# Grouped attention: the order of two pieces of GpSimd's work at a batch's border

### Which function is being tuned?

```
scale = 1.0 / math.sqrt(HEAD_DIM)
scores = jnp.einsum('bghsd,bgtd->bghst', qh, kh) * scale
probs = jax.nn.softmax(scores, axis=-1)
out = jnp.einsum('bghst,bgtd->bghsd', probs, vh)
out = out.transpose(0, 3, 1, 2, 4).reshape(b, s, D_MODEL)
return out @ Wc.T + bc
```

### What does the change do?

At the first slot of batches 1, 2 and 3, GpSimd normalises the last head of the batch before it takes the low halves of the next head, and VectorE takes that head's reciprocal after the second of four maxima instead of after the third. Elsewhere the order stays.

```diff
@@ GpSimd
             for n in range(NH):
                 b, s, G, h = n // HEADS, n % HEADS, n // HPG, n % HPG
+                border = b and s == 0
+                if border:
+                    normalise(n - 1)
                 if 1 <= n and n + 1 < NH:
                     lower_exps(n + 1)
...
                 lows_of(wides(b, s))
-                for done in finished(n):
+                for done in finished(n) if not border else ():
                     normalise(done)
@@ VectorE, slot(n)
                     maxima(G + AHEAD, h, 0)
                     maxima(G + AHEAD, h, 1)
+                border = b and s == 0
+                if border:
+                    inverse(n - 1)
                 if settled(b, s) is not None:
                     hidden_lo(settled(b, s), len(SC) - 1)
...
                     maxima(G + AHEAD, h, 2)
-                for done in finished(n):
+                for done in finished(n) if not border else ():
                     inverse(done)
```

### What does the profiler show before the change?

One profiled execution on the slowest core, in us unless ns is written; L12 is line 12 of the kernel. 1 busy time (PEld: TensorE's weight loads), 2 busy tenths in 40 slices (PEclk: granted clock), 3 DMA queues, 4 the chain that ended last, 5 costly groups with the idle time before them and its releaser, 6 DMA issues. The chain is left out here.

```text
span 1250.3 us, 21811 instructions
## 1 busy us (share of the span) xinstructions
PE 1019.8 (82%) x7454; PEld 560.8 (45%) x7455; DVE 690.4 (55%) x1301; ACT 622.2 (50%) x1060; POOL 597.7 (48%) x586
## 2 busy tenths in 40 slices
PE   4660389999858989799989999989879999999910
PEld 2330144444424554555555555444345656555600
DVE  3999588888857875655665562356222222222225
ACT  1774468888746985776676556121113333332300
POOL 1100203332215995978687689544543240475155
PEclk9975599999957999899999999989899999999955
DMA  8303051111149910000000000413746352796258
GB/s 313 153 0 134 0 245 41 61 41 61 41 96 397 385 40 1 26 23 9 10 27 2 1 18 18 140 68 131 256 165 196 123 193 78 248 322 217 68 169 251
DMA packets 87575, 149.02 MB, mean 119 GB/s; under 512 B 23504, under 2 KB 41680, under 8 KB 86608
## 3 DMA queue, kind: packets, MB, share of 16 engines
q1 hardware_dynamic: 69184, 108.35, 24.9%
q10 hardware_dynamic: 13200, 22.95, 5.7%
q0 software_dynamic: 5120, 16.78, 4.2%
HBM read 92.20 MB, written 55.85 MB: 118 GB/s over the span
## 5 line engine op out<-in xcount | busy, mean ns | idle before, releaser
L1578 DVE TENSOR_REDUCE mid_mx<-mid_psM 128x1 f32<-128x512 f32 x256 | 167.8, 683 | 35.7 <-PE mid_psM L983 34.0
L1845 POOL TENSOR_TENSOR routed_place<-routed_place 128x3840 bf16<-128x3840 f32 (+1 forms) x22 | 106.2, 4841 | 163.0 <-DMA routed_place<-in_w2T 163.0
L1423 ACT ACTIVATE routed_place<-mid_psS 128x512 f32<-128x512 f32 x256 | 148.5, 601 | 67.0 <-PE mid_psS L994 66.0
L1288 POOL TENSOR_TENSOR routed_place<-routed_place 128x512 bf16<-128x512 f32 x161 | 167.4, 1069 | 10.3 <-ACT routed_place L1423 10.3
L551 PE MATMUL ffn_psG<-first_wgv,ffn_hqT 128*128 128x512 bf16 x512 | 118.5, 386 | 1.4 <-ACT ffn_hqT L607 1.4
L983 PE MATMUL mid_psM<-mid_KT,routed_place 96*128 96x512 bf16 x256 | 104.8, 411 | 11.9 <-DVE mid_mx L1578 8.1
L994 PE MATMUL mid_psS<-routed_place,mid_KT 98*128 98x512 bf16 x256 | 101.0, 398 | 4.0 <-ACT routed_place L1423 3.2
L2060 DVE TENSOR_TENSOR moe_hT<-moe_psH,moe_hT 128x256 bf16<-128x256 f32 x40 | 17.0, 425 | 145.5 <-ACT moe_hT L2017 145.5
L1960 PE MATMUL moe_psY<-routed_place,moe_hT 128*128 x360 | 88.3, 389 | 5.9 <-issue 3.3
L1940 PE MATMUL moe_psA<-routed_place,moe_xT 128*128 x480 | 81.8, 319 | 4.2 <-DVE moe_xT L2056 3.4
L1288 POOL TENSOR_TENSOR mid_E_lo<-routed_place 128x512 bf16<-128x512 f32 (+1 forms) x79 | 81.5, 1059 | 5.3 <-ACT routed_place L1423 5.3
(11 more groups left out here) (271 smaller groups left out, 2174.2 us busy)
## 6 DMA issues: line engine op xcount, KB each, us to landing
tokens_sorted<-mid_hT SPq DMA_DIRECT2D x12, 1024.0 KB, 14.1
routed_place<-in_w1T SPq DMA_DIRECT2D x16, 704.0 KB, 4.7
routed_place<-in_w3T SPq DMA_DIRECT2D x16, 704.0 KB, 6.7
routed_xin<-tokens_sorted ACTq DMA_DIRECT2D x40, 256.0 KB, 2.8
experts_out<-moe_y ACTq DMA_DIRECT2D x40, 256.0 KB, 3.3
first_raw<-in_w_gvT SPq DMA_DIRECT2D x4, 2048.0 KB, 14.9
experts_out<-mid_hT SPq DMA_DIRECT2D x8, 1024.0 KB, 14.2
routed_place<-in_w2T SPq DMA_DIRECT2D x16, 512.0 KB, 7.9
```

What stands on the lines that cost most here:

```text
L1288: pool.tensor_tensor(E_lo[n % 3][:, c0:c1], E[n % 3][:, c0:c1], E_hi[n % 3][:, c0:c1], ALU.subtract).then_inc(s_elp, 1)
L1423: act.activation(E[n % 3][:, j * CH:(j + 1) * CH], psS[q % 3][:], ACT.Exp, scale=HEAD_SCALE).then_inc(s_e, 1)
L1578: dve.tensor_reduce(mx[:, G % 2, h, i:i + 1], psM[n % 2][:], AX.X, ALU.max, negate=True).then_inc(s_mx, 1)
L1845: last = eng.tensor_tensor(r.wlo[:, slot, at], r.w[:, slot, at], r.whi[:, slot, at], ALU.subtract)
```

### How fast was the old version?

| | |
|---|---|
| time, median of 3 (lowest to highest) | 1251.07 us (1249.63 to 1251.19) |
| the profiled execution: its own time, its span | 1252.11 us, 1250.3 us |
| busy over the span: TensorE, VectorE, ScalarE, GpSimd | 1019.8, 690.4, 622.2, 597.7 us |
| 437 to 463 us (end of batch 0): TensorE, GpSimd busy of 26; granted clock | 23.94, 25.84; 1.00 |
| 463 to 500 us (batch 1 begins): TensorE, GpSimd busy of 37; granted clock | 31.20, 21.97; 0.91 |
| 500 to 560 us: TensorE, GpSimd busy of 60; granted clock | 52.23, 51.31; 0.89 |
| 560 to 640 us: TensorE, GpSimd busy of 80; granted clock | 74.06, 62.86; 0.98 |

### What was expected?

The prediction took TensorE, busy about nine tenths where the change acts, to set the pace. Shorter waits of 1.7, 0.7 and 0.7 us at the borders sum to 3.1 us saved, giving 1248.0 us, between 1246.0 and 1250.3.

### Did it help?

Change in run time: -0.51%.

The kernel after takes 1244.32 us, median of 12 (1241.49 to 1249.92), against 1250.19 us of before, also 12 (1246.81 to 1252.65): a ratio of 0.9949, 95% interval 0.9939 to 0.9960, or 5 to 8 us. A second comparison gave 0.9959 (0.9942 to 0.9976). The change saves about twice the 3.1 us that were forecast, and the time lies under the stated range.

The account below looks back on a forecast made before the run.

Parts of the forecast that it names:

- the sum of 3.1 us: Saving at the three borders from TensorE's turning starting earlier: 1.7 us at the first, 0.7 at the second, 0.7 at the third.
- the bound that 4.8 us: TensorE stands still at the three borders until the last head is normalised, 4.8 us in all, the most the change can remove.
- TensorE sets the pace at the borders, and a shorter wait moves all behind it: Where the change acts, TensorE is busy about nine tenths; what follows the borders waits for it and should move up with it.
- After normalising first, the next thing waited for is ScalarE's reading of `psU`: At the first border that reading ends at 465.19 us, so the turning moves from 466.95 to about 465.25, 1.7 us.
- GpSimd's lateness costs nothing: Next head's low halves end 0.4 us later at the first border, about 1.5 at the second; products needing them come later.
- The clock might fall for a few microseconds more, about 1254 us: Slower case: granted clock, 0.89 to 0.91 from 500 us on, falls longer under the new timing; chance of slower 0.07.

### Why was the prediction wrong?

The main cause of the measured gain, 5.9 us in the medians: two waits of TensorE became shorter, and behind both its clock no longer fell to half speed. The step that failed is the sum of 3.1 us, which priced a wait of TensorE at its own length, and with it the bound that 4.8 us, all of the waiting for the last head, is the most that the change can remove. The clock stood in the prediction only as a danger, never as something that the change could give back; behind the first two borders it gave back 2.88 and 1.69 us.

- **TensorE sets the pace at the borders, and a shorter wait moves all behind it.** Right. ScalarE's work stood 1.65, 0.66 and 0.60 us earlier right behind the three waits, 2.9 us for the 3.1 forecast (1.7, 0.7, 0.7), and what followed moved up with it. The nine tenths of busy time from which this was argued are 31.20 of 37 us, 0.84, right behind the first border, and part of that was matmuls at half clock.
- **After normalising first, the next thing waited for is ScalarE's reading of `psU`.** Right: the turning starts at 465.45 us, behind a read that ends at 465.31, for the 465.25 forecast.
- **The sum.** Wrong by a missing term. In the kernel before, TensorE stood idle for 2.76 us at the first border, and from 468.2 to 475.1 us its granted clock was 0.51, near the 1.2 GHz level; the projection's twelve matmuls of 128x512 started 427 ns apart. In the kernel after they start 216 ns apart at a granted clock of 1.0, which is 2.4 GHz, and TensorE's work behind them comes 2.88 us earlier on top of the shorter wait, 2.5 of it in these twelve. Behind the second border it is 1.69 us more. By the Trainium skill, TensorE: Matmul & The Clock Gate, section "Wait — 56ns, not 53.3ns?", back-to-back matmuls of 512 columns start 426.7 ns apart on the cold array and 215.7 ns apart on the warm one; the traces agree with both, at 427 and 216 ns.
- **Shown, not only argued.** With the old order and the old wait, and twelve matmuls of constants in the wait at the first border, the kernel took 1247.32 us, 0.9963 of before, and was 2.87 us earlier behind the projection. With the new order and the 2.8 us of idleness put back there, it was no earlier than before (0.02 us later); filling that same wait made it 2.80 us earlier, and the medians of those two kernels, as ratios to before, lie 2.9 us apart. At this border what counts is how long TensorE idles, and not in which order GpSimd works.
- **Part of it is given back.** Near 510 to 530 us the clock is low for 3.4 us longer than before, which costs 0.99 us. The sum of all terms is 1.65 + 2.88 - 0.99 + 0.66 + 1.69 - 0.27 + 0.60 = 6.2 us, for 5.9 us in the medians. That the two come so close is partly luck of the trace: a second trace of the same kernel agrees at the borders but loses 3.5 us in place of 0.27 near 635 us, which leaves 3.0.
- **GpSimd's lateness costs nothing.** Right for the change as it is, for which GpSimd was forecast to end the next head's low halves 0.4 and 1.5 us later: it did, by 0.4 and 1.5 us, and ScalarE's work behind them kept its shift. But it hangs on VectorE's part, which the prediction did not weigh. Without it GpSimd waited 3.74 us for the reciprocal at the third border, VectorE waited for GpSimd, TensorE for VectorE, and 3.4 us were lost there.
- **The clock might fall for a few microseconds more, about 1254 us.** It did fall longer near 510 us, but fell less at the borders, where the waits went.

What could have been read beforehand: the granted clock was 0.91 over 463 to 500 us of the kernel before. A narrower window right behind the wait has 0.51, beside a group of 12 matmuls that took 5.30 us, while the same group one slot later took 2.76.

Three things stay open. The second border's 1.69 us are not certain in each execution: with the wait of about 1.1 us there the clock fell behind it in the kernel before and in the one with the new order at the first border alone, and did not in the one whose first wait was filled. With the bare wait put back, the kernel took the time of before, though its second border was still 2.4 us better in the trace and its third 0.6; the long fall near 635 us took 3.4 us in that trace. The mean granted clock of its 12 timed executions, 0.9105 in the median against 0.912 in the 27 of the kernel before beside them, points to such a fall in most of them, but only one has a trace. The same holds for the 5 to 6 us that the kernel without VectorE's part lost, of which 3.4 are shown at the third border. And a fall near 635 us stands in all six traces with GpSimd's new order and in neither of the two with the old one: its length varies by chance, but whether the new order brings it is not settled.

### What carries over to other kernels?

Price an idle gap of TensorE at its length plus what its clock may cost behind it: compare the length of one group of equal matmuls behind the gap with the same group elsewhere, and read the granted clock in a narrow window there. A gap that can't be removed can be filled with matmuls into a free bank; behind the first border that brought 2.8 to 2.9 us here and delayed nothing. When work is put ahead on one engine, move what it waits for ahead as well, or the engine stands still with everything queued behind it.

### What did the runs show of the hardware?

- A wait of 2.8 us of TensorE was followed by 6.8 us at half clock in both traces that had it, and by no such fall in the six that shortened or filled it.
- TensorE's busy time does not show the fall: 6.38 us of 6.90 at half clock with 16 matmuls, 6.34 of 6.90 at full with 64.
- The same program's clock falls differ between executions: 3.4 us long near 635 us in one trace of the kernel after, 10.2 us in the other. The Trainium skill, TensorE: Matmul & The Clock Gate, section "What's actually happening", says of a kernel's start that the number of slow matmuls varies from run to run, because the watching behind the clock gate is free-running. The two traces show such a variation in the middle of a kernel, and not its reason.
